# An issue window of six chunks for the last group's transfers

### What is the reference?

```python
deg = jnp.clip(jnp.sum(adj, axis=1, keepdims=True) + 1.0, 1.0, None)
h_neigh = (adj @ X + X) / deg                    # adj: 8192 x 8192, X: 8192 x 64, float32
z = jnp.concatenate([X, h_neigh], axis=1) @ W + b
out = jax.nn.relu(z)
out = out / jnp.maximum(jnp.linalg.norm(out, axis=1, keepdims=True), L2_EPS)
x = _layernorm(x + out, axis=-1)
```

### What does the change do?

For a chunk of the last group, SP waits also until the chunk six places ahead has landed; the first six of these are behind chunks 26 to 31 of group 1. Each slot has its own semaphore `chunk_landed[slot]`, which a transfer raises by 16, and `landing` is the value at which that chunk is in. Nothing else changes: order, sizes, slots and the work of the other engines stay.

```diff
 SLOTS = 14
+
+WINDOW = 6
...
                     sp.wait_ge(chunk_multiplied, c.index - SLOTS + 1)
                     sp.wait_ge(chunk_summed, min(c.index - SLOTS + 1, SUMMED))
+                if c.group == LAST:
+
+                    back = CHUNKS[c.index - WINDOW]
+                    sp.wait_ge(chunk_landed[back.slot], back.landing)
                 src = adj[c.at * P:(c.at + c.width) * P].rearrange("(p n) -> p n", p=P)
                 sp.dma_start(ring[:, c.slot, 0:c.width], src).then_inc(chunk_landed[c.slot], 16)
```

### What does the profiler show before the change?

One profiled execution on the slowest core, in us unless ns is written; L12 is line 12 of the kernel. 1 busy time (PEld: TensorE's weight loads), 2 busy tenths in 40 slices (PEclk: granted clock), 3 DMA queues, 4 the chain that ended last, 5 costly groups with the idle time before them and its releaser, 6 DMA issues.

```text
span 121.6 us, 1912 instructions; the slowest of 8 cores (117.7 to 121.6 us)
## 1 busy us (share of the span) xinstructions
PE 87.0 (72%) x676; PEld 46.6 (38%) x676; DVE 73.0 (60%) x90; ACT 21.4 (18%) x58; POOL 1.0 (1%) x9
## 2 busy tenths in 40 slices
PE   0000099999999998879999999868486448965910
PEld 0000022546455443436435666323131116965910
DVE  2000044777777777667959597889998658136051
ACT  0000500031131111113211130050024001042300
POOL 3000000000000000000000000000000000000000
PEclk9999999999999999999999999999999999999595
DMA  3998999999999999999999999999999999993200
GB/s 86 328 267 251 321 329 353 310 356 353 331 339 331 353 339 334 331 356 356 318 338 348 346 338 344 350 309 352 337 305 327 320 292 363 349 292 125 81 0 13
DMA packets 7785, 36.10 MB, mean 297 GB/s; under 512 B 992, under 2 KB 1760, under 8 KB 5600
## 3 DMA queue, kind: packets, MB, share of 16 engines
q1 hardware_dynamic: 7632, 35.92, 88.6%
q10 hardware_dynamic: 144, 0.07, 0.3%
HBM read 35.72 MB, written 0.26 MB: 296 GB/s over the span
## 4 chain that ended last, share of the span: by engine, by line
SPq 57%; DMA 23%; PE 10%; issue 5%; DVE 2%; ACT 1%; DVEq 0%; ACTq 0%
SPq L194 56%; DMA ring<-adj 23%; PE last_ps L442 8%; PE hT_ps L431 1%; PE zn_ps L510 1%; PE deg_ps L522 1%; ACT hT L247 0%; SPq L187 0%; DVE out_sb L402 0%; SPq L192 0%; SPq L191 0%; ACT std L259 0%; DVE z L340 0%; DVE y L374 0%; DVE stats L384 0%
## 5 line engine op out<-in xcount | busy, mean ns | idle before, releaser
L431 PE MATMUL hT_ps<-ring,x_sb 128*64 128x512 f32 (+1 forms) x256 | 56.7, 568 | 26.3 <-DMA ring<-adj 26.1
L301 DVE TENSOR_TENSOR sums<-sums,ring 128x2048 f32<-128x2048 f32 (+1 forms) x28 | 56.7, 2024 | 18.9 <-DMA ring<-adj 18.7
L431 PEld LDWEIGHTS hT_ps<-ring,x_sb 128*64 128x64 f32 x256 | 18.0, 140 | 52.3 <-issue 48.9
L297 DVE TENSOR_TENSOR sums<-ring 128x1024 f32<-128x1024 f32 (+1 forms) x4 | 4.3, 1089 | 15.2 <-DMA ring<-adj 15.2
L442 PE MATMUL last_ps<-xw,ring 128*64 128x65 f32 x256 | 10.0, 245 | 2.4 <-issue 2.4
L442 PEld LDWEIGHTS last_ps<-xw,ring 128*64 128x64 f32 x256 | 9.6, 160 | 3.0 <-issue 2.7
L475 PEld LDWEIGHTS z_self_ps<-w_neigh_pair,x_pairs 128*128 128x128 f32 x64 | 7.8, 191 | 4.7 <-issue 4.7
L475 PE MATMUL z_self_ps<-w_neigh_pair,x_pairs 128*128 128x128 f32 x64 | 9.1, 285 | 0.0
L241 ACT ACTIVATE xw<-z_self_ps 128x512 f32<-128x512 f32 x8 | 4.8, 599 | 20.0 <-PE z_self_ps L475 20.0
L238 ACT ACTIVATE x_pairs<-last_ps 128x512 f32<-128x512 f32 x8 | 4.8, 597 | 11.9 <-PE last_ps L460 11.9
L460 PEld LDWEIGHTS last_ps<-identity,x_sb 128*128 128x128 f32 x32 | 3.4, 141 | 6.3 <-issue 6.3
(11 more groups left out here) (43 smaller groups left out, 30.3 us busy)
## 6 DMA issues: line engine op xcount, KB each, us to landing
ring<-adj SPq DMA_DIRECT2D x16, 1024.0 KB, 32.3
ring<-adj SPq DMA_DIRECT2D x16, 768.0 KB, 29.0
ring<-adj SPq DMA_DIRECT2D x14, 256.0 KB, 12.8
x_sb<-x SPq DMA_DIRECT2D x1, 2048.0 KB, 10.6
ring<-adj SPq DMA_DIRECT2D x4, 128.0 KB, 15.5
out<-out_sb SPq DMA_DIRECT2D x1, 224.0 KB, 1.9
params_sb<-params ACTq DMA_DIRECT2D x1, 64.0 KB, 10.8
out<-out_sb SPq DMA_DIRECT2D x1, 32.0 KB, 1.5
```

The lines of the kernel that those rows point to most:

```text
L297: nc.vector.tensor_tensor(to, src[:, 0:half], src[:, half:c.width], ALU.add).then_inc(chunk_summed, 1)
L301: nc.vector.tensor_tensor(part[:, :], part[:, :], src, ALU.add).then_inc(chunk_summed, 1)
L431: last = nc.tensor.matmul(hT_ps[g][half * D:(half + 1) * D, 0:c.cols], x_sb[:, j, :], ring[:, c.slot, s * c.cols:(s + 1) * c.cols], start= ...
```

### What were the times without the change?

| | |
|---|---|
| time, median of 3 | 123.84 us (123.06 to 125.4) |
| the profiled execution, its own time | 123.16 us |
| its span on the slowest core (core 2) | 121.6 us |
| spans of the 8 cores | 117.7 to 121.6 us |
| granted clock, mean of a core | 0.975 to 0.995 |
| busy on core 2 | PE 87.0 us (72%), DVE 73.0 us (60%), ACT 21.4 us (18%) |
| DMA on core 2 | 36.10 MB, mean 297 GB/s |
| median time from issue to landing | 32.3 us (1024 KB), 29.0 us (768 KB), 12.8 us (256 KB) |
| last matmul, start of the last store | 116.0 us, 119.9 us |

### What was predicted before the run?

The prediction took PE's bound as a 2.45 us wait plus 1.5 us of lower clock, together 3.9 us. Expecting about half, it forecast 123.8 - 2.0 = 121.8 us, range 119.6 to 124.3.

### Faster or slower?

New time over old: 1.0132, so slower.

The kernel became slower: 124.54 us against 123.24 us (medians of 22 runs each), a ratio of 1.0132 with a 95% interval of 1.0106 to 1.0158. That is 1.6 us by the ratio. (In some executions of each kernel some cores show a lower clock and the time is longer; the ratios leave these out, so they are not the quotients of the medians, and of the profiles with a window of ten and with a single wait, taken in such executions, only the transfers are read.) In the profiled execution all eight cores span 120.3 to 121.8 us (before 117.7 to 121.6 us): the slowest core hardly moved, the others came up to it.

A forecast was written before the change was run, and what follows sets the result against it.

The forecast's parts named there:

- PE's stop of 2.45 us: Slowest core, last stage: PE stands still from 108.39 for 2.45 us, waiting for a chunk held back by laggard DMA engines.
- the landings, as the prediction had it: Slowest core, last stage: chunk landings, not PE, set the pace; evenly spread they would end at 110.5 instead of about 113.
- The 3.9 us that the prediction held to be within reach: Last stage on PE: the wait of 2.45 us plus 1.5 us of lower clock; about half expected as gain.
- the lower clock behind it: PE's last 113 matmuls, after the wait: 5.19 us at the lower clock of 0.52 instead of 3.7, so 1.5 us.
- laggards speed up when the others are held back: Last stage's DMA: holding leading engines within six chunks gives laggards less competition, helping only where they share something.
- The rival that the prediction named: Last stage: a late laggard starves fifteen engines at each issue; stage 2 to 3 us longer, 126.3 us; slower by over 2%: 0.10.
- the chain of steps behind PE stays: After PE's last matmuls: the chain behind PE was claimed to stay as it is; no size was given.

### Why was the prediction wrong?

The prediction said 121.8 us, within 119.6 to 124.3; measured were 124.54 us, outside and on the other side. The main cause: with at most six chunks in flight, the DMA engines that run ahead use up their share while SP waits for the slowest one. From 100 to 106 us the cores moved 1.41 MB instead of 2.09 MB (means of 8), and the last chunk landed at 114.7 instead of 112.5 us. With ten chunks instead of six the landing was back at 112.5 us and the ratio at 1.0023; with a single such wait, on one chunk of 50, the last chunk landed at 114.7 us too and the ratio was 1.0119 (1.0009 to 1.0229). Idle engines are about half of the missing bytes: their busy share fell by 16%, and in the time in which they were busy they moved a fifth less, for a reason that stays open.

- That PE's stop of 2.45 us, ahead of its last 113 matmuls, is a wait for laggard DMA engines was wrong, and it is the step that made the forecast a gain. The 63 matmuls in front of the stop are chunks 38 to 41, of 16 matmuls each, less the very last one. So the matmul that PE stood still for belongs to chunk 41, which was complete at 107.29 us on core 2, the slowest, and of which PE had multiplied the rest; even chunk 42 was complete at 108.34 us, just before the stop at 108.39 us, and PE went on only at 110.83 us. The row named as its releaser "issue", which is to say nothing that the profile shows, and no DMA. The core's DMA view of 108 to 110.8 us holds what that of 106 to 108.4 us has not, a packet of 16 KB on the instruction queue (queue: packets, MB, busy share):

```profile
q1 hardware_dynamic: 452, 0.64, 75.5%
q8 instruction: 1, 0.02, 2.2%
```

  PE waited for its next block of instructions: on each of the eight cores it went on 1.3 to 1.6 us after such a packet had ended. With 128 instructions put ahead of everything, the stop moved 63 matmuls earlier. On core 2 the last matmul started 3.0 us behind the last landing: PE with its stop and its lower clock paced the end there, and not the landings, as the prediction had it. On six of the other seven it started 0.4 to 0.7 us behind, and there the landings did. The Trainium skill, "Runtime: NRT & Kernel Launch", section "Instruction fetch mechanics", says that instructions come in blocks of 16 KiB, fetched by the sequencer's own DMA queue, and calls the cost mostly hidden. The block's size agrees with the trace; the cost does not, since 0.95 to 2.60 us of it were exposed on each of the eight cores, and the measurement decides.

- The 3.9 us that the prediction held to be within reach (2.45 us of the stop and 1.5 us of the lower clock behind it) fell with it. The stop stood behind the same matmul after the change, 0.95 to 2.02 us long. The clock was not given back either: on three cores, and on one before, PE ran its last 113 matmuls for the most part at half clock, in 5.0 to 5.2 us, where the cores at the full clock had taken 3.6 to 3.9 before.

- That laggards speed up when the others are held back was not borne out. Chunk 37 was complete at 104.2 us before and at 104.3 us after, although the fast engines had stood still, and from there to chunk 42 the slowest engine took 5.2 us instead of 3.6. The lead, the time from the first engine's end of a chunk to the last one's, shrank from 3.5 to 1.6 us at chunk 42 because the leaders waited, not because the laggards hurried. Nor did the lead need shrinking: in the kernel before the engines ended at different times, yet PE was only 1.0 us behind the last landing. The Trainium skill, "DMA: Bandwidth & Descriptors", section "Two DMAs through the same engine are not ordered", notes that nothing orders DMAs across the 16 engines. The trace agrees: 3.5 us lay between the first and the last engine of a chunk.

- The rival that the prediction named, that a late laggard starves the others and the kernel ends at 126.3 us, was the right mechanism, given too little weight (a chance of 0.10 for slower by over 2%) and too high a price. Its condition was a lead longer than six chunks, 5 us, less a transfer's latency, but it put a number on neither lead nor latency. The runs do. A window of six has only five chunks behind the one waited for, 1.3 MB or 3.9 us at 340 GB/s. The lead is 3.5 us. On core 0 chunk 37, issued at 100.4 us into dry queues, was through on its first engine at 103.0 us, of which that engine's 16 KB are 0.8 us, so that a transfer's start is about 1.7 us. Lead and start are 5.2 us and exceed the 3.9 us. At the edge of the group it is worse, as five chunks of 128 and 256 KB are about 1.0 MB, or 3 us, behind a chunk of 768 KB. The stage stretched by 2.2 us, within the 2 to 3 us that the rival named, but the time by 1.6 us and not 2.5; in the profile before, the slowest core was held by PE and not by its last landing, which would make the price smaller, but that it accounts for the difference is not shown. Nor did the others starve at each issue: the rate was back at 290 to 319 GB/s from 106 to 110 us. With the wait on the first six chunks of the group alone the ratio was 1.0160, with the wait on the other twelve alone 1.0156, and with the single wait 1.0119, so that the losses do not seem to add up over the waits.

- That the chain of steps behind PE stays was right: from the start of the last matmul to that of the last store it is 4.1 us on the slowest core of either profile.

### What carries over to other kernels?

A window on transfers in flight should leave, behind the transfer waited for, as many bytes as are moved in the lead of the fastest DMA engine over the slowest plus the time from an issue to its first data. Here that is an estimate of 3.5 us and 1.7 us, or 1.8 MB at 340 GB/s. Six chunks leave 1.3 MB and the kernel lost 1.6 us; ten leave 2.4 MB, and no loss could be told from the noise; nothing in between was tried. Count bytes, not transfers, above all where the transfers become smaller. And before a stop of an engine is called a wait for data, read the releaser beside it: a stop marked "issue" that stands behind the same instruction on every core, in the middle of data that has landed, points to the program and not to the data. Adding instructions ahead of it tests that, as it moved the stop here.

### What did the runs show of the hardware?

The gap in the transfers had two halves of about the same weight. From 100 to 106 us the DMA share of the eight cores, on average, was 0.79, 0.90 and 0.90, where it had been 1.05, 1.02 and 1.03: that is the idling. But the busy engines were also slower. Packets of 2048 bytes took 131 ns on average between 102 and 106 us with the window of six, 140 ns with four, and 95 ns both before and with ten; their median is 84 ns before and with six, so it is a part of the packets that takes much longer. Bytes for each unit of share fell by 19% (1.41/2.59 against 2.09/3.10), the share itself by 16%. So for about four microseconds behind the gap the engines moved less while they counted as busy: with six the packets are at 106 ns from 106 to 108 us. Whether this comes from short queues, from SP's issues close together, or from all engines reading the same chunk at once was not tried.

The granted clock fell to half (1.2 instead of 2.4 GHz) soon after PE had gone on behind its stop, on core 2 of the kernel before and on cores 0, 2 and 5 of the kernel after. A stop alone does not explain it: core 3 of the kernel before stood still for 2.60 us, longer than core 2, and kept the full clock. Windows of core 2 after (answering to the earlier trace rows, the clock is the third number from the end):

```profile
108.00:110.00 2.00, 1.21 (x31) 1.00 (x31) 0.50 (x3) 1.11 (x8) 0.00 (x0) 1.00 0.95 312
110.00:112.00 2.00, 1.29 (x24) 1.29 (x26) 1.20 (x9) 0.57 (x3) 0.00 (x0) 0.73 0.88 273
112.00:114.00 2.00, 2.00 (x43) 2.00 (x41) 0.34 (x2) 1.20 (x4) 0.00 (x0) 0.50 0.66 211
```

On these cores the last 113 matmuls took 5.0 to 5.2 us, and in the kernel before 3.6 to 3.9 us at the full clock. On cores 0 and 2 after, PE and not the last landing set the end: the last matmul starts 1.5 us behind it. Core 2, the slowest before, was at the lower clock in that profile and had a stop of 2.45 us, which its landings did not force on it. So the slowest cores of the two profiles differ by only 0.2 us while the mean of the last matmul's start moved by 1.9 us.
